# Layer 1 front: el rows copied by ScalarE without their bias, both biases in the er rows

**Profiler page.** One profiled execution on the slowest core, in us unless ns is written; L12 is line 12 of the kernel. 1 busy time (PEld: TensorE's weight loads), 2 busy tenths in 40 slices (PEclk: granted clock), 3 DMA queues, 4 the chain that ended last, 5 costly groups with the idle time before them and its releaser, 6 DMA issues. The chain is left out here.

```text
span 2070.2 us, 37638 instructions
## 1 busy us (share of the span) xinstructions
PE 1740.8 (84%) x9605; PEld 1434.1 (69%) x9606; DVE 1287.5 (62%) x4809; ACT 1113.4 (54%) x3142; POOL 966.7 (47%) x1083
## 2 busy tenths in 40 slices
PE   4788887778788279999999476899999999967898
PEld 3456665666555179999999365777777777757898
DVE  7568886667677811111111597899989999974311
ACT  3366667777675223333333132677777777755543
POOL 1747777776664311111111545776777777500000
PEclk8799998998899689999999798999999999988999
DMA  5635555444440655555554533454444455400000
GB/s 161 162 93 143 134 133 131 128 130 115 115 104 14 213 195 183 186 187 181 178 178 153 120 95 101 130 149 122 127 128 127 129 130 130 105 9 6 14 21 25
DMA packets 144266, 252.64 MB, mean 122 GB/s; under 512 B 36722, under 2 KB 98984, under 8 KB 143976
## 3 DMA queue, kind: packets, MB, share of 16 engines
q0 software_dynamic: 45408, 124.48, 23.4%
q1 hardware_dynamic: 89524, 118.58, 18.7%
q10 hardware_dynamic: 9172, 7.75, 1.1%
HBM read 229.87 MB, written 20.85 MB: 121 GB/s over the span
## 5 line engine op out<-in xcount | busy, mean ns | idle before, releaser
L2593 POOL DMA_INDIRECT _and_layer_el_of_sources<-el_table,src_by_step x420 | 400.4, 953 | 174.0 <-issue 94.9
L1721 POOL DMA_INDIRECT xn_of_sources<-h_table,src_by_step x415 | 399.7, 963 | 160.9 <-issue 93.6
L2251 PE MATMUL ps<-xn_of_sources,_mix_sum_weighted_onehot 128*128 128x257 f32 x840 | 279.5, 431 | 25.1 <-DVE edge_sums L1965 20.6
L3154 PE MATMUL ps<-_and_layer_el_of_sources,ance_and_weighted_onehot 128*128 128x257 f32 x840 | 259.1, 395 | 35.4 <-DVE xn_then_edge_sums L2951 31.2
L3120 PE MATMUL ps<-combine_and_layer_er,e_and_layer_dst_onehot_T 128*128 x840 | 259.3, 393 | 21.7 <-DMA _and_layer_el_of_sources<-el_table,src_by_step 17.6
L1067 ACT ACTIVATE experts_hidden_T<-ps,experts_g_b_b 128x128 f32<-128x128 f32 x448 | 127.6, 368 | 270.3 <-PE ps L1110 270.3
L1965 DVE TENSOR_TENSOR edge_sums<-edge_sums,ps 128x257 f32 x399 | 165.1, 414 | 105.9 <-PE ps L2251 78.2
L1110 PEld LDWEIGHTS ps<-experts_xe_T,experts_expert_w 128*128 128x128 f32 x1792 | 210.2, 193 | 6.3 <-DVE experts_xe_T L1033 2.3
L1110 PE MATMUL ps<-experts_xe_T,experts_expert_w 128*128 128x128 f32 x1792 | 210.8, 276 | 2.9 <-DVE experts_xe_T L1033 2.9
L1121 PE MATMUL ps<-expert_w,experts_hidden_T 128*128 x896 | 202.8, 379 | 0.8 <-DVE experts_y_rows L1041 0.8
L3154 PEld LDWEIGHTS ps<-_and_layer_el_of_sources,ance_and_weighted_onehot 128*128 128x128 f32 x840 | 153.9, 194 | 70.8 <-DVE xn_then_edge_sums L2951 42.2
(11 more groups left out here) (464 smaller groups left out, 3145.8 us busy)
## 6 DMA issues: line engine op xcount, KB each, us to landing
experts_expert_w<-in_eW SPq DMA_DIRECT2D x56, 1024.0 KB, 5.0
score_mix_sum_rel_bcast<-rel_by_step_rows SPq DMA_DIRECT2D x84, 160.0 KB, 3.2
bine_and_layer_rel_bcast<-rel_by_step_rows SPq DMA_DIRECT2D x105, 128.0 KB, 3.1
expert_w<-in_eW SPq DMA_DIRECT2D x8, 1024.0 KB, 10.6
y_by_slot<-experts_y_rows ACTq DMA_DIRECT2D x56, 128.0 KB, 1.7
xn_of_sources<-h_table,src_by_step POOLq DMA_INDIRECT x420, 3.0
_and_layer_el_of_sources<-el_table,src_by_step POOLq DMA_INDIRECT x420, 3.0
h_table<-xn_and_x SPq DMA_DIRECT2D x5, 642.5 KB, 4.1
```

The source lines that it names most:

```text
L1721: nc.gpsimd.indirect_dma_start(got[:, g % LANES, j, :], None, S.htab_dram, bass.IndirectOffsetOnAxis(ap=S.srcX[:, g * GROUP + j:g * GROUP ...
L2251: mm(ps[:, sums_bank(m), 0:D + 1], hotw[:, g % 2, j, :], got[:, g % LANES, j, :], start=True, stop=True).then_inc(ph["sums_psum"], 1)
L2593: nc.gpsimd.indirect_dma_start(got[:, g % LANES, j, :], None, S.eltab_dram, bass.IndirectOffsetOnAxis(ap=S.srcX[:, g * FOUR + j:g * FOUR + ...
L3154: mm(ps[:, sums_bank(m), 0:D + 1], hotw[:, g % 2, j, :], got[:, g % LANES, j, :], start=True, stop=True).then_inc(ph["sums_psum"], 1)
```

**Timings so far.**

| what | value |
|---|---|
| time, median of 3 | 2069.75 us (2067.72 to 2073.85) |
| time of the profiled execution | 2071.92 us |
| its span | 2070.2 us |
| busy: TensorE, VectorE, ScalarE, GpSimd | 84%, 62%, 54%, 47% |
| granted TensorE clock, mean | 0.932 |
| front of layer 1 | from about 1160 to 1252 us |
| last phase, feed-forward | from about 1844 us |

**Reference program.**

```python
def _L1_gnn_ref(feat, W_src, b_src, W_dst, b_dst, attn, src, dst):
    el = feat @ W_src + b_src
    er = feat @ W_dst + b_dst
    e = leaky_relu(el[src] + er[dst], 0.2)
    score = e @ attn
    smax = segment_max(score, dst)
    ex = exp(score - smax[dst])
    a = ex / segment_sum(ex, dst)[dst]
    return segment_sum(el[src] * a[:, None], dst)
...
xn = _layernorm(x)
x = x + _L1_gnn_ref(xn, ...) + _L1_mix_ref(xn[None], ...)[0]
x = x + _L1_ffn_ref(_layernorm(x)[None], ...)[0]
```

**Modification.** The el rows leave PSUM by a ScalarE copy, without a bias. The er rows get both biases. The dot of the el bias with the attention vector is added to the scores where the gathered dots are. The feed-forward adds the el bias times the sum of the weights to each tile's edge sums. The epsilon of the first norm comes in as the bias of ScalarE's root, so VectorE's addition of it goes.

```diff
--- before.py
+++ after.py
@@ -1393,6 +1393,10 @@
 
             def add_sums(n):
                 g = norms[n]
+                for t in g:
+                    own(v.scalar_tensor_tensor(S.acc[:, t, 0:D], S.el_bias[:, 0:D], S.acc[:, t, D:D + 1],
+                                               S.acc[:, t, 0:D], ALU.mult, ALU.add))
+                own.wait()
                 for t in g:
                     own(v.scalar_tensor_tensor(S.X[:, t, :], S.acc[:, t, 0:D], inv[:, t:t + 1], S.X[:, t, :],
                                                ALU.mult, ALU.add))
@@ -2484,7 +2488,8 @@
         LANE = FOUR * (D + 1)
         yr = lanes_flat[:, 0:YS * 2 * D].rearrange("p (k m d) -> p k m d", m=2, d=D)
         el = lanes_flat[:, 3 * LANE:3 * LANE + 2 * RING * (D + 1)].rearrange("p (e r d) -> p e r d", e=2, d=D + 1)
-        rows = lanes_flat[:, 6 * LANE:6 * LANE + D + 1]
+        rows = S.el_bias
+        small = ph.sb("eps_of_norm", [P, 1])
         bd = lanes_flat[:, 6 * LANE + 2 * D:6 * LANE + 3 * D]
         prod = lanes_flat[:, 7 * LANE:7 * LANE + 3 * D].rearrange("p (c d) -> p c d", d=D)
         Ws = lanes_flat[:, 8 * LANE:8 * LANE + 2 * (D + 1)].rearrange("p (c d) -> p c d", d=D + 1)
@@ -2653,8 +2658,19 @@
             def root(t):
                 if t is None:
                     return
-                act.wait_ge(ph["eps_done"], t + 1)
-                a.activation(rstd[:, t:t + 1], rstd[:, t:t + 1], ACT.Sqrt).then_inc(ph["sqrt_done"], 1)
+                if t == 0:
+                    act.wait_ge(ph["eps_made"], 1)
+                act.wait_ge(ph["moments_done"], t + 1)
+                a.activation(rstd[:, t:t + 1], mv[:, t, 1:2], ACT.Sqrt, bias=small[:, 0:1]).then_inc(ph["sqrt_done"], 1)
+
+            def el_row(t):
+                if t is None:
+                    return
+                k = t // RING
+                if k >= 2 and t % RING == 0:
+                    act.wait_ge(ph[f"el_out{k % 2}"], 16 * (k // 2))
+                act.wait_ge(ph["el_psum"], t + 1)
+                a.activation(el[:, k % 2, t % RING, :], ps[:, t % 2, 0:D + 1], ACT.Copy).then_inc(ph["el_done"], 1)
 
             def normalise(t):
                 if t is None:
@@ -2671,6 +2687,7 @@
                              ).then_inc(ph["xT_ready"], 1)
 
             for u in range(FRONT):
+                el_row(front(u - 3))
                 copy_T(front(u - 2))
                 normalise(front(u - 1))
                 for piece in ROOTS_AT.get(u, ()):
@@ -2731,22 +2748,6 @@
                     return
                 dve.wait_ge(ph["stats_done"], t + 1)
                 v.bn_aggr(mv[:, t, :], stats[:, t, :]).then_inc(ph["moments_done"], 1)
-
-            def eps(t):
-                if t is None:
-                    return
-                dve.wait_ge(ph["moments_done"], t + 1)
-                v.tensor_scalar_add(rstd[:, t:t + 1], mv[:, t, 1:2], 1e-5).then_inc(ph["eps_done"], 1)
-
-            def el_row(t):
-                if t is None:
-                    return
-                k = t // RING
-                if k >= 2 and t % RING == 0:
-                    dve.wait_ge(ph[f"el_out{k % 2}"], 16 * (k // 2))
-                dve.wait_ge(ph["el_psum"], t + 1)
-                v.tensor_tensor(el[:, k % 2, t % RING, :], ps[:, t % 2, 0:D + 1], rows[:, :], ALU.add
-                                ).then_inc(ph["el_done"], 1)
 
             def er_row(t):
                 if t is None:
@@ -2862,7 +2863,7 @@
                     dve.wait_ge(ph[f"gathered{g % LANES}"], 16 * FOUR * (g // LANES + 1))
                 for g, h, n in parts(c):
                     y = x[:, g % CHUNK * FOUR:(g % CHUNK + n) * FOUR].rearrange("p (g j) -> p g j", j=FOUR)
-                    own(v.tensor_tensor(y, y, got[:, h:h + n, :, D], ALU.add))
+                    own(v.scalar_tensor_tensor(y, y, rows[:, D:D + 1], got[:, h:h + n, :, D], ALU.add, ALU.add))
                 own.wait()
                 for g, h, n in parts(c):
                     own(v.memset(got[:, h:h + n, :, D], 1.0))
@@ -2959,6 +2960,7 @@
                 own(v.tensor_scalar(row_cut[:, :, :], row_cut[:, :, :], -BIG, None, ALU.mult))
                 own.wait()
 
+            v.memset(small[:, :], 1e-5).then_inc(ph["eps_made"], 1)
             v.memset(dn[:, :, :, :, P:P + 1], 1.0)
             own(v.memset(raw[:, :, :], 0.0))
             own.wait()
@@ -2979,20 +2981,19 @@
                     own.wait()
                 combine_second(front(u))
                 offsets(front(u - 1))
-                el_row(front(u - 3))
                 if u == 1:
                     for c in range(2):
                         own(v.tensor_tensor_reduce(out=prod[:, c, :], in0=Ws[:, c, 0:D], in1=S.attn[:, :], scale=1.0,
                                                    scalar=0.0, op0=ALU.mult, op1=ALU.add, accum_out=Ws[:, c, D:D + 1]))
                     own(v.tensor_tensor_reduce(out=prod[:, 2, :], in0=rows[:, 0:D], in1=S.attn[:, :], scale=1.0, scalar=0.0,
                                                op0=ALU.mult, op1=ALU.add, accum_out=rows[:, D:D + 1]))
+                    own(v.tensor_tensor(bd[:, :], bd[:, :], rows[:, 0:D], ALU.add))
                     own.wait()
                     dve.sem_inc(ph["dots_ready"], 1)
                     own(v.tensor_scalar(attn[:, :], S.attn[:, :], 0.4 / 0.6, None, ALU.mult))
                 statistics(front(u))
                 er_row(front(u - 3))
                 moments(front(u))
-                eps(front(u))
                 if u == 6:
                     row_cuts()
                     dve.sem_inc(ph["prepared"], 1)
@@ -3284,6 +3285,7 @@
         S.acc = shared[:, :].rearrange("p (t d) -> p t d", d=D + 1)
         S.XN = shared[:, 0:NODE_TILES * D].rearrange("p (t d) -> p t d", d=D)
         S.heads_flat = sb("heads_then_weights", [P, 2 * RING * 2 * (P + 1)])[:, :]
+        S.el_bias = sb("el_bias_and_dot", [P, D + 1])
         combine_score_mix_sum_layer1(nc, S, A, ffn_weights(nc, S, A))
         S.sW3, S.b3, S.fW3 = sb("shared_w3", [P, D]), sb("output_biases", [P, D]), sb("expert_w3_1", [P, 2, D])
         ffn_layer1(nc, S, A, out)
```

**Predicted.** In the front, TensorE's loop sets the pace without head pieces, and full VectorE with them. Front -4.2, tail -1.4 and feed-forward +1.5 sum to -4.1 us, giving 2065.6 us, range 2060.5 to 2070.5.

**After the run.** Change in run time: -0.31%.

The kernel after takes 2066.1 us (median of 18, 2059.01 to 2072.09) against 2069.39 us before (median of 18, 2064.05 to 2077.15). The ratio is 0.9969, with a 95% interval of 0.9958 to 0.9981: 6.4 us less, by the interval 3.9 to 8.7. The times of one kernel spread over some 13 us, so the two medians differ from what the ratio says by a few microseconds.

The account below looks back on a forecast made before the run.

Parts of the forecast that it names:

- TensorE's loop of 2.69 us a product as a floor under the front: Front, full stretch of 18 tiles: copy, el, er and transposes take 18 x 2.69 = 48.4 us; with head sums 55.6 us.
- the 0.49 us a tile: Front, VectorE: removed el and epsilon additions, issued back to back, are worth about 0.34 and 0.15 us for each tile.
- The size of that gain, 4.2 us of at most 6.4: Front, full stretch of 62 us: at most 6.4 us can go; 4.2 us taken because both sides wait in order.
- The ceiling: Front, 18 tiles: VectorE needs 53 us, TensorE's loop with three head sums 55.6 us, so at most 6.4 us go.
- The tail, 1.4 us: Front's end: last el row no longer stands behind a head reduction, so table write and first gather come 1.4 us earlier.
- ScalarE takes the copies in time in which it waited anyway: Front: ScalarE, 23 of 60 us busy, takes el copies of about 0.4 us each while waiting for the transposes.
- the way in which the forecast could have turned over: Front: in-order el copies lengthen TensorE's loop by 0.4 us for 25 tiles, about 2081 us in all; slower had chance 0.06.
- The feed-forward, +1.5 us: Feed-forward: 25 added VectorE operations of about 0.44 us; first three tiles delay transposes about 1.5 us, later ones fall into idle time.

**Why the prediction held, and where a term was off.**

The prediction said 2065.6 us, 2060.5 to 2070.5, 4.1 us less than before; measured were 2066.1 us and a ratio that stands for 6.4 us less. That is 0.31% (0.19% to 0.42%), so the outcome lies just beyond the 0.3% within which the prediction thought it likeliest to stay. Its mechanism was right. That 2065.6 and 2066.1 lie so close is in part luck: the times of one kernel spread over some 13 us, and one term was 1.3 us too small.

Some words for what follows. The front is the first stage of layer 1. For each of 25 tiles of nodes VectorE combines two expert rows and takes their moments, ScalarE normalises, TensorE transposes and makes two products, el and er. In between VectorE works off pieces of the per-head normalisation, the head pieces. The products' stretch is the time from the first to the last instruction of the el products; the tail goes from there to the first gather of the next stage.

**The cause.** Where head pieces fill VectorE, its time set the pace of the front, and the change took two instructions a tile from it, the el row's addition and the epsilon's. That shortened the front by 6.4 us: 5.5 in the products' stretch and 1.5 in the tail, less 0.6 by a later first product. With both put back on VectorE, all else as changed, the front took 95.6 us and the kernel was 0.15% above the one before (0.05% below to 0.35% above); with the change it took 88.1 us, before it 94.5. With only the el copy back it took 92.6 us, with only the epsilon back 90.6 us. Both profiles of the kernel before also ran 3.4 us at half clock around the 21st product. That is not the cause: the kernel with both back on VectorE kept full clock there, and its 10th to 25th products took 51.3 us against 50.3 before.

**TensorE's loop of 2.69 us a product as a floor under the front.** Right. From the tenth to the last el product the kernel before took 50.3 us, the changed one 45.2 us, and the loop alone needs 44.9 us. That is why the 0.49 us a tile taken off VectorE are not all seen: over these fifteen tiles they are 7.4 us, and 5.1 came.

**The size of that gain, 4.2 us of at most 6.4 "with in-order waits on both sides".** This term was too small: over the 18 tiles that the prediction counted, from the seventh product to the last, 62.3 us became 56.8, so 5.5 us went. Two steps of it were off, and they partly cancelled. The ceiling took 2.4 us for each of the three batches of head sums, their own length; in the loop a batch costs 1.5 us (two products 4.29 + 2.59 us apart instead of twice 2.69), since part of it runs while TensorE waits for the copy anyway. So the floor was 52.9 us and not 55.6, and up to 9.4 us could have gone. Against that the waits cost more than the 2.2 us taken off for them: the changed kernel stayed 3.9 us above the floor. Of these 2.1 lie at the eighth product, where VectorE comes to the combination of the tile only after two long head-piece instructions of 1.45 and 1.49 us, and ScalarE waits 2.34 us for it before it can normalise (timeline, after):

```profile
1193.19 0.60 ACT L2679 ACTIVATE xn_then_edge_sums<-x,_and_layer_el_of_sources 128x256 f32<-128x256 f32 x1 [2.34 <-DVE _and_layer_el_of_sources L2737]
```

Another 1.1 lie at the ninth product, where TensorE, after waits of 0.94 and 1.45 us, ran 3.4 us at half clock: that interval took 3.80 us, and 2.69 us in the two kernels that kept full clock there. The last 0.6 lie at the tenth and the twentieth.

**The tail, 1.4 us.** Right: from the last product to the first gather 7.0 us before, 5.5 us after, and 7.1 us with the el rows back on VectorE; in the three other kernels that leave the copies to ScalarE it took 5.8 to 6.1 us. The last el row no longer stands behind a head reduction.

**ScalarE takes the copies in time in which it waited anyway.** Right. With each row copied twice, 9.8 us more of work, the products' stretch grew by 0.9 us, and by 0.3 us from the tenth product on. So the way in which the forecast could have turned over, a copy that lengthens the 2.69 us loop, isn't there: the el product is done more than a microsecond ahead of the transposes for which ScalarE waits next.

**The feed-forward, +1.5 us.** Right at its place: the first product of the experts starts 1.4 us later (9.4 us against 8.0 us into the phase), and without the addition at 8.0 us again. At the phase's end this cost is not shown: without the addition the phase took 225.3 us, with it 225.1. It takes 222.1 to 227.2 us in kernels that all have the addition, and which differ in the clock that TensorE is granted in its first 100 us, from a mean of 0.90 in the shortest to 0.81 in the longest.

**Not in the prediction.** It put nothing ahead of the first product, and the first product now starts 0.6 us later. One thing seen there is that the first root of the front now waits for a load of ScalarE's table. Timeline of before, where that load was done at 1148.74 us, during an earlier wait:

```profile
1161.97 0.48 DVE L2700 SCALAR_TENSOR_TENSOR x<-_and_layer_el_of_sources,first_weight,x 128x256 f32<-128x256 f32 x1 [11.59 <-DMA _and_layer_el_of_sources<-y_by_slot,slots_of_node]
...
1163.47 0.18 DVE L2733 BATCH_NORM_AGGREGATE _and_layer_el_of_sources<-_and_layer_el_of_sources 128x2 f32<-128x6 f32 x1
...
1163.87 0.20 ACT L2657 ACTIVATE _and_layer_el_of_sources<-_and_layer_el_of_sources 128x1 f32<-128x1 f32 x1 [13.85 <-DVE _and_layer_el_of_sources L2739]
```

and of the kernel after:

```profile
1165.79 0.48 DVE L2717 SCALAR_TENSOR_TENSOR x<-_and_layer_el_of_sources,first_weight,x 128x256 f32<-128x256 f32 x1 [11.44 <-DMA _and_layer_el_of_sources<-y_by_slot,slots_of_node]
...
1167.29 0.18 DVE L2750 BATCH_NORM_AGGREGATE _and_layer_el_of_sources<-_and_layer_el_of_sources 128x2 f32<-128x6 f32 x1
...
1167.56 1.28 ACT L2664 ACT_TABLE_LOAD   x1 [25.62 <-DVE _and_layer_el_of_sources L2750]
...
1168.85 0.29 ACT L2664 ACTIVATE _and_layer_el_of_sources<-_and_layer_el_of_sources,ne_and_layer_eps_of_norm 128x1 f32<-128x1 f32 x1
1169.18 0.16 DVE L2731 RECIPROCAL _and_layer_el_of_sources<-_and_layer_el_of_sources 128x1 f32<-128x1 f32 x1 [0.66 <-ACT _and_layer_el_of_sources L2664]
```

From the end of the moments to the root's start it takes 0.22 us before and 1.38 us after. The first instruction with the root got a second wait and a bias, and the load stands behind the waits; which of the two moved it wasn't separated. Little of it is seen: in both kernels VectorE waits in between for the gathered rows of the second tile, and its reciprocal starts 3.4 us into the front against 3.1. The first el product starts 7.6 us into the front against 7.0 and 6.5 in the two profiles of before. By the second product the load is no longer on the path: that product starts 11.0 us into the front in both profiles of before, and 11.7 to 12.1 us in all six kernels with the change or parts of it, though two of these, with the epsilon back on VectorE, have the load early (11.7 and 12.1 us). What all six have and the kernel before has not is VectorE's addition of the two biases, 0.42 us, ahead of it; it is the likely cause, but no run takes it out. The Trainium skill, "ScalarE: Activation LUTs", section "What ACT_TABLE_LOAD costs", states about 1283 ns for a load and some 93 ns for a bias that is a column of 128; the trace agrees with both, 1.28 us for the load and 0.29 against 0.20 us for the root.

**The sum.** Front -6.4, feed-forward +1.4: 5.0 us less, inside the measured 3.9 to 8.7. The same sum, front plus feed-forward's head, gives -0.5 us with the el copy back (measured -0.4, interval -5.2 to +4.3), -2.5 with the epsilon back (-1.0, -5.4 to +3.1), -6.7 without the bias addition in the feed-forward (-5.8, -10.8 to -1.0), -3.7 with the double copy (-2.9, -6.8 to +1.2) and +2.5 with both back (+3.1, -1.0 to +7.2). What lies between 5.0 and 6.4 us can't be told from noise by these times; the second stage, 585.0 us in the profile after and 588.0 and 588.3 in the two before, may hold it: some 3 us of that arise in one place, where both profiles of before ran 7 us at half clock.

**What to carry to other kernels.**

Where two loops lie close together, work out the time of each over the same stretch: the slower one after the change is the floor. Take a batch of work in the loop at what it adds between two turns (1.5 us here) and not at its own length (2.4 us). Look for waits above the floor at their place: here they were 3.9 us, nearly all at the first batch of head pieces and 0.3 us from the tenth product on. Taking an instruction off a full engine is worth up to its slot in that engine's queue, however few columns it has: putting 25 additions on one column back cost 2.5 us here, 25 row copies of 0.42 us 4.5 us, 1.7 of it at the last tile. And look at what stands behind what at the last tile, since that wait goes to the next stage undiluted.

**What the runs showed of the hardware.**

- A root with a bias taken as a column took 0.29 us, one without 0.20 us.
- The table load of 1.28 us went from a place ahead of the wait to one behind it when the first root got two waits instead of one and a bias; with one wait and no bias again (epsilon back on VectorE) it was done 12 to 13 us ahead of the first root's data. Four profiles show it early, four late.
- After a wait of 1.9 us in otherwise dense work TensorE was granted half its clock (1.2 GHz of 2.4) for about 7 us in both profiles of the kernel before, at the same place of the program; in five of the six others, with nearly the same instructions there, it stayed at full clock, in one of them after a wait of 1.85 us.
- In the front waits of 0.9 to 1.8 us and then 1.1 to 1.7 us stood ahead of the eighth product in all eight profiles; six ran 3.4 us at half clock behind them, which cost 1.0 to 1.4 us at the ninth product, and two kept full clock.
- Phases with the same code differ by more than this change's terms: the feed-forward by 5 us, the start of the front by 7.6 us. Times inside a phase, from a fixed instruction to another, repeated within 0.6 us in the two profiles of the kernel before, and only they told the terms apart.
